# The same stages of four sequences in another order on all five engines, with other PSUM banks

### What does this kernel compute?

```
x = x + layernorm(mlstm(layernorm(x)))          # 8 heads of 64
y = x
for l in range(2):
    h = shift_token(y)                          # half of the channels come from the row before
    q, k, v = split(h @ wqkv[l])                # 128 -> 3 * 512
    q, k = rotary_xpos(l2norm(q) * qs, l2norm(k) * ks)
    y = y + local_attention(q, k, v) @ wo[l]    # windows of 64, with the window before
    h = layernorm(shift_token(y)) * g + b
    a, g = split(h @ w1[l] + b1[l])             # 128 -> 2 * 341
    y = y + (a * gelu(g)) @ w2[l] + b2[l]
x = x + layernorm(y)
```

### What does the change do?

No operation is added, removed or resized. All places in SLOTS are dealt out anew, and so are the digits of BANKS; the lines of the table are also written in another order, which plays no part. Each tuple below holds the places of the four sequences; the first is TensorE's, then follow those of ScalarE, VectorE, GpSimd and SyncE.

```diff
 SLOTS = {
...
     MLSTM: {
-        "x_turn": ((  0,   8,  30,  37), (  0,   4,  15,  18), None, None, None),
-        "gates": ((  1,  10,  38,  39), (  1,   7,  30,  23), (  4,  12,  39,  36), None, None),
-        "heads_q": ((  3,  16,  72,  40), (  6,  10,  42,  19), None, None, None),
-        "gate_bias": ((  4,  12,  51,  46), None, (  5,  13,  40,  38), None, None),
-        "heads_k": ((  2,  11,  59,  41), None, (  7,  14,  47,  34), None, None),
-        "heads_v": (( 27,  20,  78,  57), ( 14,  13,  46,  32), None, None, None),
-        "heads_o": ((  9,  17,  79,  44), (  8,  12,  47,  22), None, None, None),
-        "decays0": ((  5,  14,  66,  48), (  3,   9,  37,  25), None, (  7,  10,  26,  17), None),
-        "weights0": (( 13,  18,  74,  47), None, ( 15,  17,  59,  48), None, None),
...
+        "x_turn": ((  0,   6,  21,  23), (  0,   4,  14,  13), None, None, None),
+        "gates": ((  1,   9,  30,  38), (  1,   7,  34,  21), (  4,  10,  41,  33), None, None),
+        "heads_k": ((  2,  11,  46,  41), None, (  8,  15,  40,  38), None, None),
+        "gate_bias": ((  3,  12,  54,  44), None, (  6,  12,  44,  36), None, None),
+        "decays0": ((  5,  13,  63,  48), (  3,   9,  36,  23), None, (  7,   9,  25,  18), None),
+        "heads_q": ((  4,  10,  47,  39), (  5,   8,  25,  19), None, None, None),
+        "heads_o": (( 27,  15,  71,  55), ( 15,  11,  41,  29), None, None, None),
+        "heads_v": (( 29,  19,  78,  61), ( 16,  12,  46,  35), None, None, None),
+        "weights0": (( 16,  17,  77,  56), None, ( 16,  17,  58,  46), None, None),
...
     1: {
-        "layer_in": (( 58,  50, 112, 101), ( 33,  24,  76,  63), None, None, None),
-        "query0": (( 60,  52, 115, 104), ( 34,  26,  78,  66), ( 50,  42,  96,  86), ( 24,  19,  44,  39), None),
-        "key0": (( 61,  53, 117, 107), ( 35,  27,  80,  70), ( 51,  44,  97,  89), ( 25,  21,  46,  41), None),
-        "value0": (( 92,  70, 119, 106), ( 54,  40,  82,  69), None, None, (  3,   2,  11,   7)),
-        "query1": (( 67,  54, 120, 108), ( 38,  29,  83,  71), ( 54,  45, 100,  91), ( 28,  22,  48,  42), None),
-        "key1": (( 69,  55, 121, 110), ( 39,  31,  84,  74), ( 55,  46, 103,  94), ( 29,  23,  49,  43), None),
-        "value1": (( 68,  93, 124, 103), ( 56,  55,  89,  73), None, None, (  5,   4,  13,   9)),
...
+        "value0": (( 82,  59, 128, 109), ( 47,  33,  93,  76), None, None, (  7,   3,  14,  11)),
+        "value1": (( 86,  57, 133, 111), ( 49,  44,  99,  78), None, None, (  8,   4,  16,  12)),
+        "layer_in": (( 58,  50, 112, 100), ( 32,  24,  73,  61), None, None, None),
+        "query0": (( 65,  51, 114, 102), ( 38,  26,  75,  64), ( 52,  43,  96,  87), ( 24,  19,  45,  40), None),
+        "key0": (( 70,  52, 115, 103), ( 40,  27,  77,  66), ( 54,  45,  99,  88), ( 26,  21,  46,  41), None),
+        "query1": (( 73,  53, 116, 104), ( 42,  30,  80,  70), ( 55,  47, 103,  89), ( 28,  22,  49,  42), None),
+        "key1": (( 76,  60, 129, 110), ( 43,  31,  91,  72), ( 59,  48, 112,  92), ( 30,  23,  50,  44), None),
...
     2: {
-        "residual": ((213, 200, 229, 221), None, (184, 172, 202, 195), None, ( 28,  26,  31,  30)),
-        "mlp_in": ((220, 225, 238, 232), (184, 191, 200, 195), None, None, None),
-        "mlp_up0": ((222, 228, 241, 234), (187, 193, 202, 198), (197, 201, 216, 207), None, None),
-        "mlp_up1": ((223, 230, 240, 236), (188, 194, 203, 199), (199, 203, 217, 211), None, None),
-        "mlp_up2": ((231, 233, 242, 239), (196, 197, 204, 201), (204, 205, 218, 215), None, None),
-        "mlp_down": ((235, 237, 244, 243), None, (208, 212, 222, 220), None, None),
-        "final_stats": (None, None, (210, 214, 223, 221), ( 84,  85,  87,  86), None),
-        "final": (None, None, (213, 219, 225, 224), None, ( 33,  32,  35,  34)),
...
+        "residual": ((212, 206, 226, 221), None, (181, 176, 198, 195), None, ( 28,  27,  31,  30)),
+        "final": (None, None, (225, 218, 223, 224), None, ( 35,  32,  33,  34)),
+        "mlp_up0": ((232, 230, 237, 233), (203, 193, 199, 194), (211, 201, 207, 204), None, None),
+        "mlp_in": ((222, 219, 235, 229), (188, 186, 197, 192), None, None, None),
+        "mlp_up1": ((227, 228, 238, 231), (204, 196, 201, 195), (212, 203, 209, 205), None, None),
+        "mlp_up2": ((242, 236, 239, 234), (205, 200, 202, 198), (217, 208, 210, 206), None, None),
+        "mlp_down": ((244, 240, 241, 243), None, (221, 213, 215, 219), None, None),
+        "final_stats": (None, None, (222, 214, 216, 220), ( 87,  84,  85,  86), None),
...
 BANKS = (
-    "0123456701623176012304537162054362741305762413057613246053271465071504761250036012356506510640762352",
...
+    "0123456701423472015673462071537415632017546132074615073250761327561075163260370541235641723604721036",
...
```

More of the change, by code:

```diff
@@ L41 @@
         "picks": (None, None, None, (  0,), None),
+        "scale_weights": (None, (  2,), None, (  5,), None),
+        "split_biases": (None, None, (  3,), None, None),
         "masks": (None, None, None, (  2,), None),
[L43 to L46, removed]
+        "fold_biases": ((  7,), None, (  9,), None, None),
@@ L47 @@
+        "scale_tables": (None, None, None, (  6,), None),
     },
     MLSTM: {
-        "x_stats": (None, None, (  0,   3,   9,   8), (  1,   3,   6,   8), None),
-        "x_norm": (None, None, (  1,   6,  11,  16), None, None),
-        "x_turn": ((  0,   8,  30,  37), (  0,   4,  15,  18), None, None, None),
-        "gates": ((  1,  10,  38,  39), (  1,   7,  30,  23), (  4,  12,  39,  36), None, None),
-        "heads_q": ((  3,  16,  72,  40), (  6,  10,  42,  19), None, None, None),
-        "gate_bias": ((  4,  12,  51,  46), None, (  5,  13,  40,  38), None, None),
@@ L71 @@
-        "mlstm_residual": (None, None, ( 41,  33,  85,  73), ( 18,  15,  38,  35), None),
-        "mlstm_out": (None, None, ( 43,  35,  87,  76), None, (  1,   0,   8,   6)),
-    },
-    1: {
-        "layer_in": (( 58,  50, 112, 101), ( 33,  24,  76,  63), None, None, None),
[18 rows of a table removed]
[L94 to L97, removed]
[3 rows of a table removed]
-        "mlp_down": ((143, 133, 189, 171), None, (121, 112, 160, 147), None, ( 15,  14,  25,  19)),
-    },
@@ L103 @@
-    2: {
-        "layer_in": ((153, 138, 194, 176), (115,  98, 153, 136), None, None, None),
[18 rows of a table removed]
-        "residual": ((213, 200, 229, 221), None, (184, 172, 202, 195), None, ( 28,  26,  31,  30)),
-        "shifted": (None, None, (190, 176, 206, 198), ( 79,  80,  83,  82), None),
-        "shifted_norm": (None, None, (192, 193, 209, 200), None, None),
-        "mlp_in": ((220, 225, 238, 232), (184, 191, 200, 195), None, None, None),
[3 rows of a table removed]
-        "mlp_down": ((235, 237, 244, 243), None, (208, 212, 222, 220), None, None),
-        "final_stats": (None, None, (210, 214, 223, 221), ( 84,  85,  87,  86), None),
-        "final": (None, None, (213, 219, 225, 224), None, ( 33,  32,  35,  34)),
+        "x_turn": ((  0,   6,  21,  23), (  0,   4,  14,  13), None, None, None),
@@ new lines @@
+        "x_stats": (None, None, (  0,   2,  11,   5), (  1,   3,   8,   4), None),
+        "mlstm_out": (None, None, ( 42,  37,  86,  77), None, (  1,   0,   5,   2)),
+        "gates": ((  1,   9,  30,  38), (  1,   7,  34,  21), (  4,  10,  41,  33), None, None),
+        "x_norm": (None, None, (  1,   7,  13,  14), None, None),
+        "heads_k": ((  2,  11,  46,  41), None, (  8,  15,  40,  38), None, None),
+        "gate_bias": ((  3,  12,  54,  44), None, (  6,  12,  44,  36), None, None),
@@ new lines @@
+        "decays0": ((  5,  13,  63,  48), (  3,   9,  36,  23), None, (  7,   9,  25,  18), None),
+        "heads_q": ((  4,  10,  47,  39), (  5,   8,  25,  19), None, None, None),
+        "decays1": ((  8,  14,  69,  49), (  6,  10,  39,  28), None, ( 11,  10,  27,  20), None),
+        "heads_o": (( 27,  15,  71,  55), ( 15,  11,  41,  29), None, None, None),
+        "heads_v": (( 29,  19,  78,  61), ( 16,  12,  46,  35), None, None, None),
[9 rows of a table added]
+        "outputs_norm": (None, None, ( 32,  25,  72,  62), None, None),
@@ new lines @@
+        "mlstm_project": (( 45,  40,  99,  94), None, ( 35,  31,  79,  70), ( 16,  14,  36,  33), None),
+        "mlstm_residual": (None, None, ( 39,  34,  83,  73), ( 17,  15,  38,  34), None),
+    },
+    1: {
+        "value0": (( 82,  59, 128, 109), ( 47,  33,  93,  76), None, None, (  7,   3,  14,  11)),
+        "value1": (( 86,  57, 133, 111), ( 49,  44,  99,  78), None, None, (  8,   4,  16,  12)),
+        "layer_in": (( 58,  50, 112, 100), ( 32,  24,  73,  61), None, None, None),
[4 rows of a table added]
+        "residual": ((121, 108, 170, 151), None, (101,  91, 143, 128), None, (  9,   6,  17,  15)),
[5 rows of a table added]
+        "mlp_down": ((144, 130, 188, 171), None, (122, 110, 161, 145), None, ( 13,  10,  19,  18)),
[7 rows of a table added]
```

(21 more changed lines are left out.)

### What did one profiled run look like?

How to read it: one execution, slowest core, us unless ns; L and a number is a source line. 1 busy time by engine, 2 the same in 40 slices (tenths; PEclk the granted TensorE clock), 3 DMA queues, 4 the chain that set the end, 5 groups by cost and what they waited for, 6 DMA issues and landing times.

```text
span 305.7 us, 6842 instructions; the slowest of 8 cores (299.9 to 305.7 us)
## 1 busy us (share of the span) xinstructions
PE 258.7 (85%) x2480; PEld 189.1 (62%) x2480; DVE 241.2 (79%) x561; ACT 187.9 (61%) x524; POOL 197.3 (65%) x240
## 2 busy tenths in 40 slices
PE   0878997987888896969898599997999997879992
PEld 0563664765345565867656486855748674879881
DVE  2794578888899999897988957888768899575486
ACT  1055842143816680869566869797967997797330
POOL 7465111031699967234899998899989999963032
PEclk9997999999779999979999989999999999799997
DMA  7970000000000000020100100200011000001002
GB/s 156 303 255 2 2 3 0 2 1 9 6 5 0 19 1 2 3 62 0 45 10 19 26 11 1 46 9 3 10 44 36 12 6 4 17 12 28 10 0 69
DMA packets 9858, 9.54 MB, mean 31 GB/s; under 512 B 5729, under 2 KB 7777, under 8 KB 9698
## 3 DMA queue, kind: packets, MB, share of 16 engines
q1 hardware_dynamic: 9538, 8.57, 10.4%
q10 hardware_dynamic: 288, 0.56, 0.7%
HBM read 5.45 MB, written 0.52 MB: 20 GB/s over the span
## 4 chain that ended last, share of the span: by engine, by line
DVE 46%; PE 30%; issue 7%; POOL 7%; ACT 7%; DMA 2%; DVEq 1%; SPq 0%; POOLq 0%
DVE prod L1191 8%; DVE stats L1040 4%; PE bank L623 4%; ACT work L964 3%; DVE ss L1194 3%; PE bank L546 3%; PE bank L536 3%; DVE smax L1212 3%; PE bank L611 3%; DVE nrm L1053 3%; PE bank L612 3%; PE bank L440 2%; DVE qT L1163 2%; POOL rotr L824 2%; DMA th<-bias_rows_in 2%
## 5 line engine op out<-in xcount | busy, mean ns | idle before, releaser
L964 ACT ACTIVATE work<-bank,nbias,rs 128x128 f32<-128x128 f32 x128 | 57.2, 474 | 11.3 <-DVE nbias L1214 11.3
L831 POOL TENSOR_TENSOR rs<-ss,minus_half 128x8 f32<-128x8 f32 x32 | 53.9, 1684 | 2.9 <-POOL rotr L824 2.1
L800 POOL TENSOR_SCALAR veps<-mv 128x2 f32<-128x2 f32 x28 | 6.1, 218 | 71.9 <-DVEq L1047 71.7
L824 POOL TENSOR_TENSOR rotr<-prod 128x256 f32<-128x256 f32 x64 | 45.5, 732 | 7.1 <-DVEq L1199 2.8
L546 PE MATMUL bank<-wqkv_sb,sT 128*128 128x512 f32 x96 | 47.5, 622 | 1.0 <-ACT sT L932 0.5
L1191 DVE TENSOR_TENSOR prod<-bank,rot 128x1024 f32<-128x1024 f32 x32 | 39.1, 1221 | 6.7 <-DVE prod L1191 3.2
L964 ACT ACTIVATION_READ_ACCUMULATOR work<-bank,nbias,rs 128x1 f32 x128 | 28.3, 221 | 0.0
L546 PEld LDWEIGHTS bank<-wqkv_sb,sT 128*128 128x128 f32 x96 | 17.4, 197 | 16.8 <-issue 13.1
L947 ACT ACTIVATE sqr<-bank 128x512 f32<-128x512 f32 x32 | 18.8, 611 | 8.9 <-PE bank L546 7.9
L1212 DVE TENSOR_REDUCE smax<-bank 128x4 f32<-128x512 f32 x32 | 21.9, 684 | 1.3 <-DVE mv L1044 0.4
L801 POOL TENSOR_TENSOR rstd<-veps,minus_half 128x2 f32<-128x2 f32 x28 | 20.6, 735 | 2.3
(11 more groups left out here) (144 smaller groups left out, 664.3 us busy)
## 6 DMA issues: line engine op xcount, KB each, us to landing
work<-v SPq DMA_DIRECT2D x16, 128.0 KB, 2.3
wqkv_sb<-wqkv_in SPq DMA_DIRECT2D x1, 1536.0 KB, 12.7
stream<-stream SPq DMA_DIRECT2D x16, 56.0 KB, 2.0
work<-w_in SPq DMA_DIRECT2D x1, 682.0 KB, 8.8
x_in<-x SPq DMA_DIRECT2D x4, 128.0 KB, 8.3
mw<-mlstm_w_in ACTq DMA_DIRECT2D x1, 512.0 KB, 6.7
mw<-mlstm_w_in SPq DMA_DIRECT2D x1, 512.0 KB, 8.0
wo_sb<-wo_in SPq DMA_DIRECT2D x1, 512.0 KB, 12.8
```

What stands on the lines that cost most here:

```text
L824: g.tensor_tensor(r[:, w, :, a:a + 32], prod[w][:, 0, :, a:a + 32], prod[w][:, 1, :, o:o + 32], ALU.add).then_inc(g_step.sem, 1)
L831: return g.tensor_tensor(rs[b][:, t, w, :], ss[b][:, t, w, :], minus_half[:, 0:H], ALU.pow)
L964: ins = A.activation(probs[b][t][:, h, :], use.tile[:, j * P:(j + 1) * P], ACT.Exp, scale=rs[b][:, t, 0, h:h + 1], bias=nbias[b][:, t, h:h ...
```

### How long did it take before?

| | before |
|---|---|
| measured, median of 3 | 308.16 us (307.98 to 309.22) |
| span of the profiled execution, slowest core | 305.7 us |
| spans of the eight cores | 299.9 to 305.7 us |
| TensorE matmuls, busy | 258.7 us (85%) |
| VectorE, busy | 241.2 us (79%) |
| GpSimd, busy | 197.3 us (65%) |
| ScalarE, busy | 187.9 us (61%) |
| chain that ended last | VectorE 46%, TensorE 30%, issue 7%, GpSimd 7%, ScalarE 7% |

### What happened to the run time?

New time over old: 1.0195, so slower.

The kernel after takes 313.80 us, median of 4 runs (313.03 to 314.78), against 308.07 us for the kernel before, measured beside it (307.10 to 309.22). The ratio is 1.0195, with a 95% interval of 1.0162 to 1.0229: 5.7 us slower. The forecast was 306.7 us and faster. In some executions of any of these kernels the cores of one die show a lower granted clock and the time is longer; all times and ratios here compare the other, fast ones.

A forecast was written before the change was run, and what follows sets the result against it. TensorE and VectorE, busy 85% and 79% of the span, were taken to bound the kernel together. From 308.2 us, minus 2.5 us for filled waits, plus 1.0 us for a third final step: 306.7 us, range 300.5 to 314 us.

The forecast's parts named there:

- TensorE and VectorE bound the kernel, so only the order of their waits counts: Whole kernel: the two engines are busy 85% and 79%; with unchanged work, order changes only the time both wait.
- The query heads of sequence 2 move ahead, and 3.68 us on the chain become 2.5 us of gain: TensorE, 60 to 90 us: moving these heads from place 72 to 47 was to save 2.5 us of 3.68 us.
- Waits for the input of the output projection and for normalised tiles can be filled: TensorE waits of 4.1 us (mLSTM output projection) and 2.7 us (tiles): moved heads could fill them, within the 2.5 us gain.
- A third final step lies behind the last projection, 1.0 us: Kernel end: three sequences, not two, have their final step behind the last down projection, adding 1.0 us.
- TensorE is full from 280 to 300 us, so filling it otherwise wins nothing: Before the kernel's end: TensorE is busy 19.64 of 20 us, so a different order there gains nothing.
- If it is slower, then because sequence 0's projections slip, about 312 us: Middle: query and key projections slip to places 65 to 76, GpSimd and VectorE run dry by 5.3 us; slower, chance 0.34.

### Why was the prediction wrong?

**The cause of the measured 1.95%.** It is two reorderings of independent work around a transfer. By the two traces 5.4 us are lost between TensorE's places 165 and 192, where the first lies, and 2.9 us behind place 219, where the second lies; 1.4 us are won ahead of both. First, TensorE reaches the turn of sequence 3's second-layer input at 219.2 us, with too little other work behind that sequence's down projection and with the row shift issued behind another one, and waits 3.4 us; the following stages run 1.6 us longer at a reduced clock. Moving this one stage three places forward in the kernel before costs 1.00% (311.3 us), and moving it two places back in the kernel after brings that from 1.0195 to 1.0115 of the kernel before. Second, the order of the last MLPs: with the old order for what follows TensorE's place 219 the kernel after falls to 1.0106, and with the new order there the kernel before rises to 1.0122. In the kernel after TensorE waits there 1.1 and 0.6 us for two turns of MLP inputs that the old order meets ready, and a third final step adds 1.2 us behind the last matmul. With both put right the kernel took 1.0064 times the kernel before. The last 0.6% lie mainly between places 165 and 192, a stretch that still takes 30.8 us instead of 27.3 us: the turn waits 0.7 to 1.4 us, and further waits or the lower clock follow. Which exchange of stages brings them stays open; the PSUM banks moved with the stages in all of these kernels, and their share was not measured.

**"TensorE and VectorE bound the kernel, so only the order of their waits counts."** Right: TensorE's busy time differs by 1.7 us, the span by 6.6 us.

**"The query heads of sequence 2 move ahead, and 3.68 us on the chain become 2.5 us of gain."** This is the step that failed, and the only gain in the sum. Between TensorE's places 44 and 99, with the same stages done at both marks and both moves in between, the new order takes 69.7 us where the old one takes 69.4 us (mean of eight cores; single cores from 67.9 to 70.6 us in both): the gain of 2.5 us was nothing. The row was misread: the 3.68 us piece at 86.62 us is that sequence's key heads (place 59), at a granted clock of 0.66 from 86 to 91 us; the query heads at place 72 took 2.26 us. In the new order both stages took 3.62 us together at full clock from 68 to 73 us, and TensorE was 1.1 us busier from 60 to 90 us. But it waited again later, 3.5 us at once for sequence 2's normalised output of the mLSTM. VectorE, which did 25.55 us of work from 60 to 90 us where it had done 26.60 us, is the likely limit there, as its 46% of the chain says; no run tested it.

**"Waits for the input of the output projection and for normalised tiles can be filled."** Half right: the second fell from 2.7 to 1.1 us, the first went from 4.1 to 4.4 us, with one wait of 3.5 us.

**"A third final step lies behind the last projection, 1.0 us."** Right, and slightly too small: from the last matmul to the end it takes 7.2 us where it took 5.9 us. It was the only loss in the sum.

**"TensorE is full from 280 to 300 us, so filling it otherwise wins nothing."** TensorE was full there, but the loss that this put at nothing was 1.7 us. An engine that is full beside a transfer can still lose. Between sequence 2's attention residual and the turn of its MLP input lies a row shift with its normalisation, and the old order covered it with 7.5 us of other sequences' work and no wait. The new order covers 8.2 us with 6.5 us and leaves five up and four down projections behind the turn, where the old one left four and two. The kernel before with only sequence 0's last up and down projection held back to the end took 1.0117 times as long as it did unchanged, and TensorE waited 1.9 us for that turn on every core.

**"If it is slower, then because sequence 0's projections slip, about 312 us."** The size was near by luck, the mechanism was not: at place 165, long after those projections, the new order was not behind but 1.6 us ahead (mean of the cores). The stretch from 210 to 240 us, where TensorE had been busy for 29.13 of 30 us and now was for 25.81 us, has no term in the sum, although it holds the largest loss. The old profile shows no long wait there, because the old order covers one.

### What carries over to other kernels?

When stages are reordered, look first for every round trip of the old order that costs nothing, and count how much independent work lies between its start and the instruction that needs it, before and after. An absence of waits in a stretch is not slack: here four stages of 4.4 us in all just hid one shift (its last transfer was issued at 221.22 us and took 1.7 us to land, and the turn began at 223.07 us). With two stages of 2.2 us in their place, and the shift issued 1.5 us later behind its sum, it cost 5.0 us. The Trainium skill, page "DMA: Bandwidth & Descriptors", section "Rules for kernel authors", says to issue a DMA early, compute, and wait late; these traces agree, with a wait of 3.4 us where two stages stood in between and of 1.0 us where four did.

Check in each queue which of two neighbours goes first. Here two adjacent stages changed places and SyncE issued the shift needed first behind one that took it 3.0 us (216.10 to 219.07 us).

Before a price is taken from the chain, make sure which sequence the row belongs to, since buffer numbers are left out of it; the order of the stages on that engine tells.

### What did the runs show of the hardware?

A wait of TensorE can be paid for again by the matmuls behind it, and its length alone does not tell whether it is. On the slowest core of the kernel after, 3.4 us without a matmul were followed by granted clocks of 0.70 and 0.81, which cost 1.6 us; on two cores of the same execution waits of 3.2 and 2.8 us were followed by 1.00. With sequence 0's last two matmul stages held back in the kernel before, all eight cores waited 1.9 us at the same turn; on three the granted clock of the next stages fell (0.72 to 0.76 over 6 us), on five it stayed at 1.00. A wait of 1.4 us at the turn of sequence 3's input was followed by 1.00 on a core of the kernel after with that turn two places later, and by 0.76 over 7 us on a core of the same kernel with the old order behind place 219. The Trainium skill, page "TensorE: Matmul & The Clock Gate", Part 1, says that the clock is either 1.2 or 2.4 GHz by how busy the engine has lately been. The trace agrees: half of an up projection took 0.43 us at a granted clock of 1.00, and 0.85 us behind a wait.

Issuing is not free on SyncE: the three transfers of one shift kept it from 219.59 to 221.79 us in the kernel before, and from 216.10 to 219.07 us in the kernel after, longer than any single stage of TensorE in that stretch.
